# Empty places of the sorted edge list: the row that they name as their source

## The diff under test

In `sorted_views` one VectorE copy becomes two operations. The first makes, for every place, the partition's number (`part`, 1 to 128) where the record is empty (`R_REAL` is 0) and zero elsewhere; the second adds the record's source to it and writes the index list. An empty place in partition p then gathers the p-th row after row 0, where it gathered row 0. The list of indices is made once and used by all five sublayers.

```diff
         dve.wait_ge(s_rec, 16)
         dve.wait_ge(g.spilled, 16)
-        dve.tensor_copy(g.idx[:, 0, :], rec[:, :, R_SRC]).then_inc(g.sources, 1)
+        empty = near[:, 0, :]
+        c.step(dve.tensor_scalar(empty, rec[:, :, R_REAL], 0.0, g.part[:, 0:1], ALU.is_equal, ALU.mult))
+        dve.tensor_tensor(g.idx[:, 0, :], empty, rec[:, :, R_SRC], ALU.add).then_inc(g.sources, 1)
         dve.tensor_scalar(g.unreal[:], rec[:, :, R_REAL], -1.0, BIG, ALU.add, ALU.mult)
```

## The computation

```python
def _gat_layer(x, src, dst, edge_attr_full, W, att, b, ew, eb):   # x: [1250, 128]
    edge_emb = edge_attr_full @ ew.T + eb
    xw = x @ W
    xj = xw[src].reshape(-1, H, D) + edge_emb.reshape(-1, H, D)
    xi = xw[dst].reshape(-1, H, D)
    alpha = einsum(xi, att[:, :D]) + einsum(xj, att[:, D:])
    alpha = leaky_relu(alpha, 0.2)
    amax = segment_max(alpha, dst)
    ea = exp(alpha - amax[dst])
    alpha = ea / (segment_sum(ea, dst)[dst] + EPS)
    aggr = segment_sum(xj * alpha[..., None], dst)
    return aggr.mean(axis=1) + b
...
h = x
for l in range(5):
    h = _gat_layer(h, src, dst, edge_attr_full, weights[l], atts[l], biases[l], edge_ws[l], edge_bs[l])
    if l < 4:
        h = relu(h)
```

## Where the time went without the edit

| | before |
|---|---|
| median of three executions | 2584.08 us |
| the profiled execution's own time | 2574.53 us |
| its span | 2572.7 us |
| TensorE busy | 1945.1 us (76%) |
| VectorE busy | 1569.1 us (61%) |
| GpSimd busy | 1430.2 us (56%) |
| mean granted TensorE clock | 0.809 |

### Its profile

One profiled execution on the slowest core, in us unless ns is written; L12 is line 12 of the kernel. 1 busy time (PEld: TensorE's weight loads), 2 busy tenths in 40 slices (PEclk: granted clock), 3 DMA queues, 4 the chain that ended last, 5 costly groups with the idle time before them and its releaser, 6 DMA issues. The chain is left out here.

```text
span 2572.7 us, 43123 instructions
## 1 busy us (share of the span) xinstructions
PE 1945.1 (76%) x12703; PEld 1530.0 (59%) x12710; DVE 1569.1 (61%) x3947; ACT 430.8 (17%) x839; POOL 1430.2 (56%) x1330
## 2 busy tenths in 40 slices
PE   6554599967776668777777777777777776899998
PEld 3242477646776558666556666666556665556665
DVE  8878477458888798568545864486439653212222
ACT  0220132144443600010001000100010001212221
POOL 3777677636665767647773777377736773000000
PEclk8555799975555789888877887789778977899999
DMA  3000000210000112212121221211224221000000
GB/s 117 1 1 2 12 10 10 110 37 1 0 1 14 41 47 53 49 43 53 53 52 38 53 53 53 39 52 53 54 38 149 53 54 25 8 0 0 0 0 10
DMA packets 56397, 92.59 MB, mean 36 GB/s; under 512 B 25917, under 2 KB 40361, under 8 KB 55498
## 3 DMA queue, kind: packets, MB, share of 16 engines
q0 software_dynamic: 40768, 63.28, 10.7%
q1 hardware_dynamic: 15498, 27.55, 3.0%
HBM read 75.38 MB, written 15.29 MB: 35 GB/s over the span
## 5 line engine op out<-in xcount | busy, mean ns | idle before, releaser
L1571 POOL DMA_INDIRECT arena<-node_rows,idx x894 | 853.5, 955 | 413.9 <-issue 200.2
L1419 PE MATMUL ps<-arena,scratch 128*128 128x145 f32 x3720 | 663.0, 333 | 185.5 <-issue 83.4
L1419 PEld LDWEIGHTS ps<-arena,scratch 128*128 128x128 f32 x3720 | 569.3, 216 | 280.7 <-issue 275.6
L1523 DVE TENSOR_SCALAR scratch<-lane,rec,logits 128x128 f32<-128x128 f32 x1860 | 525.0, 361 | 275.3 <-PE ps L1419 270.3
L1954 PE MATMUL ps<-arena,h_sb 128*128 128x512 f32 (+1 forms) x720 | 256.5, 514 | 0.0
L689 POOL DMA_INDIRECT sorted_edges<-rec,idx x177 | 191.0, 1079 | 80.6 <-issue 52.4
L503 POOL DMA_INDIRECT paired_edges<-attr_part,idx x167 | 175.7, 1052 | 87.5 <-issue 50.3
L1954 PEld LDWEIGHTS ps<-arena,h_sb 128*128 128x128 f32 x720 | 136.3, 191 | 115.4 <-issue 115.2
L1376 PE MATMUL ps<-scratch,arena 128*128 128x80 bf16 x2880 | 155.5, 213 | 47.2 <-DVE scratch L1460 28.1
L1376 PEld LDWEIGHTS ps<-scratch,arena 128*128 x2880 | 139.5, 105 | 62.9 <-issue 56.8
L2040 DVE TENSOR_TENSOR arena<-ps,arena 128x512 f32<-128x512 f32 (+1 forms) x36 | 21.3, 592 | 227.7 <-PE ps L1954 227.7
(11 more groups left out here) (390 smaller groups left out, 2678.7 us busy)
## 6 DMA issues: line engine op xcount, KB each, us to landing
arena<-node_rows,idx POOLq DMA_INDIRECT x930
edge_counts<-arena SPq DMA_DIRECT2D x1, 6400.0 KB, 20.2
arena<-edge_counts SPq DMA_DIRECT2D x1, 6400.0 KB, 19.7
sorted_edges<-rec,idx POOLq DMA_INDIRECT x177
paired_edges<-attr_part,idx POOLq DMA_INDIRECT x167
node_rows<-h_sb SPq DMA_DIRECT2D x12, 192.0 KB, 2.0
sorted_edges<-rec SPq DMA_DIRECT2D x1, 2112.0 KB, 11.0
rec<-sorted_edges SPq DMA_DIRECT2D x1, 2112.0 KB, 8.0
```

The lines of the kernel that those rows point to most:

```text
L1419: mm = pe.matmul(g.ps[:, bass.ds(at + hd * g.HEAD, STEP)], hot[:, c % HOTS, hd, :], ring[:, c % SLOTS, :], start=False, stop=True, skip_gr ...
L1523: last = dve.tensor_scalar(hot[:, k, hd, :], g.lane[:], g.rec[:, ch, R_DLO:R_DLO + 1], lg[:, ch, hd:hd + 1], ALU.is_equal, ALU.mult)
L1571: pool.indirect_dma_start(ring[:, ch % SLOTS, 0:D], None, g.table, bass.IndirectOffsetOnAxis(ap=g.idx[:, 0, ch:ch + 1], axis=0)).then_inc( ...
```

## Measured

Run time went down by 0.56%.

The changed kernel takes 2564.19 us (median of 16 executions, 2561.29 to 2574.22), and the kernel before 2580.99 us (median of 16, 2572.95 to 2591.09). The ratio is 0.9944, with a 95% interval of 0.9929 to 0.9959: faster by 0.56%, or 14.4 us (0.0056 x 2581). The two medians themselves lie 16.8 us apart, the two means 14.7 us.

The account below looks back on a forecast made before the run. The gathers pace each sublayer's end and the finish waits for its last product. Five sublayers give back 17 to 20 us, the added pass costs 0.4 to 0.6 us: about 18 us less, 2565 us, within 2553 to 2575.

Parts of the forecast that it names:

- The main cause: Last chunks of each of five sublayers: 128 descriptors reading one row make each packet take several times as long.
- The size of the shift at TensorE: Second sublayer's end: 3.4 us less gather-to-product lag, with faster last matmuls 4.0 us; five sublayers give 17 to 20 us.
- Partly filled chunks: Gathers of chunks with some empty places: not visibly late before, so they should stay as they are.
- the finish waits for its last product: End of each sublayer: the last product releases the finish, so all the lateness lies on the path into it.
- The added pass: One VectorE pass over 128x192 numbers, once, in front of the first gathers: 0.4 to 0.6 us with its wait.
- The strongest way to the other side: Rival: late landings belong to the list's end or fallen clock, only the added pass remains; about 2585 us.

## Afterwards

### Why the prediction was right, and where it was not

**The main cause is as forecast: sharing one row in DRAM makes a gather land late.** At the end of each of the five attention sublayers some chunks hold no edge, and all 128 reads of such a chunk's gather named one row. With the row shared, the DMA engines were busy 0.64 of the time at 26 GB/s over the second sublayer's last products; with 128 different rows they were busy 0.14 of the time at 41 GB/s. From the same windows an estimate: with the row shared, 6.4 us of busy time in 10 us moved 260 KB, four gathers of 64 KB, so each kept the engines for 1.6 us, where GpSimd issues one every 1.25 us; a full chunk's took 0.26 us (3.0 us of 15 us for 765 KB). So the delay adds up from gather to gather, from 1.85 us between issue and products at the eighth chunk from the end to 5.26 us at the last. Why reads of one row are slower isn't shown. With both new operations kept but row 1 named by every empty place, the kernel took as long as before (ratio 1.0013, 0.9995 to 1.0031) and its last products trailed the gathers by 6.3 to 7.1 us again. The change itself gave 0.9944 (0.9929 to 0.9959). The Trainium skill, "DMA: Bandwidth & Descriptors", section "Latency and other measured facts", says that copies between DRAM tensors fall to half their rate at some distances between the partitions' rows. The case here is another, since all partitions read the same row, and no run here varied the distance.

**The size of the shift at TensorE was nearly right.** The forecast took it from two products of the second sublayer, 3.4 us of later start and 0.6 us of slower matmuls, and so 17 to 20 us in five sublayers. Measured, the end of the last product moved 3.65, 3.77, 3.45, 2.22 and 3.26 us nearer to the last gather, 16.4 us in sum, a little under the range. The fourth sublayer gave less, because TensorE idled 1.5 us before its last three chunks and then did them in 3.26 us. Partly filled chunks stayed as they were, as forecast: the stretches from first to last gather changed by 0.8 us in sum.

**The step that failed: "the finish waits for its last product".** The finish is the stage behind the gathers, which makes the next sublayer's table. It waits for the barrier at the end of the sublayer's block, and the last to arrive there is GpSimd, whose drain ends some us behind the last product. Before the change that drain ended 1.6 us behind TensorE's in sublayers 2 to 5; after it, 2.5 to 3.8 us. So the finishes start only 8.5 us nearer to the last gathers where the products moved by 16.4 us. The late landings had stood in front of a second wait that ended little later, and with them gone the second wait decides alone. The proof is in leaving the drain out: the finish then starts 0.5 us after the last product with either list. Without the drain, the kernel before went to 0.9977 of its time with it, and the changed one to 0.9913 of that time, from 0.9944.

**So the number came out, 2565 forecast and 2564.19 us measured, partly by luck.** The forecast subtracted about 19 us from a median of three executions, 2584.08 us; sixteen gave 2580.99 us, and the gain by the ratio was 14.4 us (10.6 to 18.3). A start that was 3 us too high and a gain that was some 2 to 5 us too large cancelled. In the traces it is 10.3 us up to the fifth finish (8.5 us from the earlier barriers, 1.0 us from the finishes, 0.8 us from the stretches between first and last gather) and 10.0 us in the span. What makes the 4 us between the traces and the timing stays open: the interval reaches down to 10.6 us, the executions of before spread over 18 us, and the profiled one was a short one.

**The added pass was sized about right and cost nothing that can be seen:** 0.65 us on VectorE where 0.4 to 0.6 was forecast. The first gather started 0.35 us later, and by the first attention block the two traces were level again (891.11 and 891.09 us).

**The strongest way to the other side is refuted.** It was that something other than the shared row makes the last gathers late. The late landings do not belong to the end of the list, nor to the fallen clock: the changed kernel gathers the same number of chunks in the same places, and its last products start 2.1 us behind the last gather's issue in the second sublayer. The fallen clock came behind the first late landing: in the second sublayer of before, the first late product began after 1.39 us of idle time and still took 0.81 us for its four matmuls, and only the next ones took 1.33 us. Those rows stand in order: 0.76 us (product of the eighth chunk from the end), 0.81 us, then 1.33 us each. Over the last products the granted clock was 0.50 before and 0.79 after. And with one row shared again, but row 1, the landings were late again.

### What to carry to other kernels

Padding in a list of indices is not free just because its weight is zero: with every empty place at one row in DRAM the products of a sublayer's last gather started 5.26 us behind its issue, with different rows 2.06 us, so spread the padding. Before a gain at the last product is counted, look for what else the next stage waits for; the barrier here waited for every engine's drain, GpSimd's last, and the drains stand in the trace with their starts and lengths, though the timeline named another engine. Read a gain against the second-latest arrival, not against zero.

### What the runs showed of the hardware that wasn't expected

GpSimd's drain behind a row of indirect gathers ends late: with different rows it ended 6.6 us after the last gather's issue in sublayers 2 to 5, though the last product had ended 2.5 to 3.8 us earlier, and the finish behind it started after 6.91 or 6.92 us in all four. With the shared row the drain ended after 7.8 to 8.2 us, so it grew with the late landings. In the first sublayer, which issues 36 of its gathers in the block before, it ended after 3.7 us (different rows). What sets those 6.6 us isn't shown.

A gain ahead of a stage can be lost in it to the clock: without the drain the finish reached TensorE earlier, and in the traced execution the first one ran at a granted clock of 0.57 and took 7.7 us longer. In both kernels TensorE had waited for VectorE ahead of that finish (2.7 us without the drain, 3.5 us with it), was granted 0.50 over the next transposes and 1.00 again when the products began. With the drain it stayed at 1.00; without it, it fell again soon after, though TensorE went on without a gap (windows of the trace without the drain: us, TensorE busy, granted clock, DMA share, GB/s):

```profile
1100.30:1102.00 1.70, 1.64 (x10) 1.00 0.00 0
1104.00:1116.00 12.00, 12.00 (x40) 0.50 0.11 33
```

The Trainium skill, "TensorE: Matmul & The Clock Gate", section "What's actually happening", says that the engine has two clocks, 1.2 and 2.4 GHz, and that activity releases the higher one. The trace agrees with the two levels: 0.50 and 1.00 in these stretches, and a median of 421 ns in place of 275 for the same matmuls. That the clock fell while TensorE was busy isn't explained by it. Why this finish lost the higher clock and the next three took no such loss (22.5 to 23.4 us) is open.
